# First attention's end rows placed between ScalarE's late weight units, and ten accumulating weight loads issued in the routing stage

**Profiler page.** The page is one execution under the profiler, slowest core; times in us unless marked ns, Lnnn a source line. Parts: engine busy times, 40 slices in busy tenths (PEclk is TensorE's granted clock), DMA queues, the critical chain, the costliest instruction groups (busy, mean ns, idle before and its releaser), DMA issues.

```text
span 808.3 us, 14731 instructions
## 1 busy us (share of the span) xinstructions
PE 717.1 (89%) x5217; PEld 654.2 (81%) x5217; DVE 544.0 (67%) x1278; ACT 342.7 (42%) x698; POOL 442.9 (55%) x532
## 2 busy tenths in 40 slices
PE   4887598985999993387899999999999999999996
PEld 2443357765999993286899999999999999999996
DVE  4999496885666663576767658677677676655533
ACT  2455334151666654145444443444344444533221
POOL 5889574016766632645366466366474663544532
PEclk9999797996999996578999999999999999999999
DMA  7789521244976693514202012021020010000000
GB/s 256 201 196 239 119 60 66 34 91 109 267 204 193 190 148 102 188 46 114 70 14 63 18 29 64 2 59 33 9 59 27 15 54 13 1 15 2 2 14 14
DMA packets 44599, 68.67 MB, mean 85 GB/s; under 512 B 7376, under 2 KB 32240, under 8 KB 44528
## 3 DMA queue, kind: packets, MB, share of 16 engines
q0 software_dynamic: 10080, 28.72, 16.6%
q1 hardware_dynamic: 34352, 38.97, 14.8%
q10 hardware_dynamic: 96, 0.04, 0.0%
HBM read 50.77 MB, written 14.84 MB: 81 GB/s over the span
## 4 chain that ended last, share of the span: by engine, by line
PE 52%; POOL 3%; DVE 3%; ACT 2%; issue 1%; POOLq 0%; DVEq 0%
PE psum L1417 19%; PE psum L1402 9%; PE psum L1449 9%; PE psum L1463 4%; PE psum L1435 3%; PE psum L1499 2%; PE psum L1489 2%; PE psum L1476 1%; POOL rows_back L1688 1%; PE psum L1537 1%; DVE lora_w_lo L1783 1%; PE psum L1517 1%; ACT lora_w_hi L1581 1%; PE psum L1507 1%; PE psum L1530 0%
## 5 line engine op out<-in xcount | busy, mean ns | idle before, releaser
L1708 POOL TENSOR_TENSOR hid<-hid,rw_sb 128x256 f32<-128x256 f32 x112 | 93.2, 832 | 152.6 <-DVE hid L1908 152.3
L1417 PE MATMUL psum<-am_hi,lora_w_hi 128*128 128x256 f32 x448 | 127.4, 284 | 2.0 <-DVE am_lo L1903 2.0
L1417 PE MATMUL psum<-am_hi,lora_w_lo 128*128 128x256 f32 x448 | 127.2, 284 | 0.0
L1417 PE MATMUL psum<-am_lo,lora_w_hi 128*128 128x256 f32 x448 | 127.1, 284 | 0.0
L1908 DVE TENSOR_TENSOR hid<-hid,psum 128x256 f32<-128x256 f32 x112 | 46.8, 419 | 115.5 <-ACT hid L1588 114.3
L1588 ACT ACTIVATE hid<-psum 128x256 f32<-128x256 f32 x112 | 42.4, 385 | 176.2 <-PE psum L1417 176.0
L1011 POOL DMA_INDIRECT rows_in<-y_scratch,slot_token x80 | 76.1, 952 | 36.2 <-issue 27.4
L1688 POOL DMA_INDIRECT rows_back<-slots_scratch,comb_idx x64 | 66.5, 1039 | 38.5 <-POOLq L702 22.9
L1417 PEld LDWEIGHTS psum<-am_hi,lora_w_hi 128*128 128x128 f32 x448 | 85.7, 191 | 2.2 <-POOL am_lo L1719 2.1
L1914 DVE TENSOR_TENSOR hid_lo<-hid,hid_hi 128x256 fp32r<-128x256 f32 x112 | 74.0, 682 | 19.5 <-ACT hid_hi L1594 14.4
L1417 PEld LDWEIGHTS psum<-am_hi,lora_w_lo 128*128 128x128 f32 x448 | 85.8, 192 | 0.0
(11 more groups left out here) (254 smaller groups left out, 2157.0 us busy)
## 6 DMA issues: line engine op xcount, KB each, us to landing
slots_scratch<-y_out SPq DMA_DIRECT2D x40, 256.0 KB, 3.8
stage<-in_moe_weights SPq DMA_DIRECT2D x18, 384.0 KB, 5.8
moe_w_lo<-in_moe_weights POOLq DMA_DIRECT2D x18, 384.0 KB, 6.6
lora_stage_early<-in_lora_weights SPq DMA_DIRECT2D x16, 384.0 KB, 3.7
x_sb<-in_x SPq DMA_DIRECT2D x4, 512.0 KB, 6.1
ctx_t<-in_ctx_t SPq DMA_DIRECT2D x4, 512.0 KB, 7.3
y_scratch<-y SPq DMA_DIRECT2D x8, 256.0 KB, 2.2
x_sb<-shared_out POOLq DMA_DIRECT2D x4, 512.0 KB, 5.0
```

The source lines that it names most:

```text
L1417: last = nc.tensor.matmul(x_banks[F % 2][:, w * GT:(w + 1) * GT], wp, ap, start=False, stop=(half == 1 and k == 2), skip_group_check=True)
L1708: nc.gpsimd.tensor_tensor(f[:, F % 2, k, :], f[:, F % 2, k, :], rw_sb[:, F // FB % 2, k, :], ALU.mult)\
```

**Starting point.**

| quantity | value |
|---|---|
| median of 3 runs | 812.98 us (809.97 to 813.65) |
| profiled execution, its own time | 810.05 us |
| span of its trace | 808.3 us |
| mean granted TensorE clock | 0.945 of full speed |
| TensorE busy | 717.1 us (89%) |
| VectorE busy | 544.0 us (67%) |
| GpSimd busy | 442.9 us (55%) |
| ScalarE busy | 342.7 us (42%) |

**Reference program.**

```python
x = x + _L0_xattn_ref(ctx, ctx, _layernorm(x), ssm_kernel, D, 8)   # 16 heads of 8, long convolution of k*v
x = x + _L0_ffn_ref(_layernorm(x), gate_weight, bias, gate_w, up_w, down_w, sh_gate_w, sh_up_w, sh_down_w)
x = x + _L1_xattn_ref(_layernorm(x), ctx, ctx)
x = x + _L1_ffn_ref(_layernorm(x), ...)
# _L0_xattn_ref
kv = jnp.einsum('bhil,bhjl->bijhl', k_, v_)
y = causal convolution of kv with ssm_kernel (by FFT)
out = jnp.einsum('bijhl,bhil->bjhl', y + kv * D, q_)
# _L0_ffn_ref: 16 experts of 128, top 4 in the best 2 of 4 groups, and a shared expert of 256
topk_weight, topk_idx = _route(hidden, gate_weight, bias)
act = silu(einsum('th,nfh->ntf', hidden, gate_w)) * einsum('th,nfh->ntf', hidden, up_w)
out = einsum('ntf,nhf,tn->th', act, down_w, weight_matrix) + _swiglu(hidden, sh_gate_w, sh_up_w, sh_down_w)
```

**Change tried.** ScalarE takes the first end rows behind weight unit 12 (of 0 to 17), units 13 to 15 behind those, the second end rows behind unit 15, and units 16 and 17 behind the second. GpSimd issues the accumulating loads of units 0 to 7 at steps 7, 10, ... 28 of the first attention; before, all 18 were issued there, at steps 5, 7, 9, 11, 12, 13, 14, 16, ... 28. The loads of units 8 to 17 are issued at the start of the routing stage, one after another on GpSimd, and TensorE waits for all ten ahead of the first routed gate and up products. No arithmetic is changed.

```diff
-LOWS_AT = {5 + 2 * k if k < 3 else 11 + 5 * (k - 3) // 4: k for k in range(FBLOCKS)}
+LOWS_EARLY = 8
+LOWS_AT = {7 + 3 * k: k for k in range(LOWS_EARLY)}
+SPLITS_FIRST, SPLITS_SECOND = 13, 16
...
-            sp.wait_ge(lo_split, 16 * (FBLOCKS - 1))
+            sp.wait_ge(lo_split, 16 * (LOWS_EARLY - 1))
...
-            for k in range(3, FBLOCKS):
+            splits_behind = {0: range(SPLITS_FIRST, SPLITS_SECOND), 1: range(SPLITS_SECOND, FBLOCKS)}
+            for k in range(3, SPLITS_FIRST):
                 weights_high(k)
             for e in range(FIRST_HALF):
                 end_rows(e)
                 x_columns(e)
                 x_high(e)
+                for k in splits_behind.get(e, ()):
+                    weights_high(k)
...
             sp.wait_ge(lora_staged, 16 * STAGE_SLOTS)
+            sp.wait_ge(later_lows, 16 * (FBLOCKS - LOWS_EARLY))
...
             def gate_up(q):
+                if q == 0:
+                    pe.wait_ge(later_lows, 16 * (FBLOCKS - LOWS_EARLY))
                 pe.wait_ge(xt_low, q + 1)
...
             last.then_inc(order_done, 1)
+            for k in range(LOWS_EARLY, FBLOCKS):
+                nc.gpsimd.dma_start(w_lo[:, W_ORDER[k], :], a["moe_weights"][W_ORDER[k]], accum_op=ALU.add)\
+                  .then_inc(later_lows, 16)
             for m in range(SHARED_STEPS):
                 if m % 2 == 0 and m >= 2:
                     add_rows(m // 2 - 1)
```

More of the change, by code:

```diff
@@ L718, in moe_phase @@
             "h_turned", "ht_high", "ht_low", "y_copied", "ctx_loaded"))
-        lora_staged = sem("lora_staged_early")
+        lora_staged, later_lows = sem("lora_staged_early"), sem("later_lows")
         block = s.enter_context(nc.Block())
```

**Effect.** New time over old: 0.9837, so faster.

The changed kernel took 797.94 us (median of 10 runs, 795.44 to 798.57), and the kernel before, measured with it, 810.4 us (806.89 to 813.65). The ratio is 0.9837, with a 95% interval of 0.9818 to 0.9857. The forecast was 801 us, between 797.5 and 805.5 us. The profiled execution of the changed kernel spans 796.4 us, against 808.3 us.

The account below looks back on a forecast made before the run. VectorE was taken to set the first attention's pace until TensorE's stop; 812.3 us, less 11.4 (stop) and 0.5 (fewer GpSimd loads), plus 0.5 (disturbed traffic), gave about 801 us, range 797.5 to 805.5 us.

Parts of the forecast that it names:

- the whole stop goes, 11.4 us: First attention, TensorE at the first end rows ahead of step 22: VectorE's loss of 11.38 us there vanishes entirely.
- it lay on the path: First attention: everything up to the routing table hangs on this chain, so the 11.4 us saved count in the kernel's time.
- fewer loads on GpSimd bring little, 0.5 us: First attention: with fewer accumulating loads on GpSimd the gain is only 0.5 us, as VectorE is the limit.
- the weight stream stays as it was: First attention, ScalarE: unit 12 still ends at 72.2 us, and the end rows follow it, done at about 76.4 us.
- the ten loads fit into idle time: Routing stage: the moved loads cost GpSimd about 12 us, where it sat idle for 13.93 us ahead of its first addition.
- the 0.5 us for disturbed traffic: Routing stage: the ten moved loads disturb other traffic, a loss of 0.5 us in the sum.
- The strongest way to the other side: First routed product: loads landing serially, 6.6 us each, delay it from about 194 to 207 us; total about 814 us.
- The spacing of 2.5 us: Loads before the change: issued every 2.5 us or so and landed in 6.6 us each.
- the argument that they overlap: Accumulating loads: issued closer together than their landing time, so they overlap, which speaks against their landing one after another.
- the time taken for the kernel before, 812.3 us: Whole kernel: starting level of the sum, roughly between the median and the profiled execution.

**Why the prediction came near, and where it was wrong.**

The main cause of the measured gain is that TensorE's stop of 11.8 us in the first attention is gone, and that nothing takes its place. The two halves of the change share it: the end rows moved ahead, and the ten loads moved out. ScalarE wrote the first end rows (the finished rows that TensorE has to transpose before it can go on) only behind all 18 weight units, at 88 us, though their scale and shift were ready at 75.2 us. After the change VectorE's product of that step began 12.2 us sooner, with no idle time before it, and the attention's 32 steps took 88.6 us instead of 100.9 us. The kernel went from 810.4 to 797.94 us.

**That the whole stop goes, 11.4 us, was right.** The rows were done at 75.6 us, where 76.4 us was forecast. That it lay on the path was right too: the table that routes tokens to experts, for which all of the attention is needed, stood 13.6 us sooner. But this needed both halves of the change, as the next point shows.

**That fewer loads on GpSimd bring little, 0.5 us, as VectorE is the limit, was wrong.** This is the step that failed. It was read from the steps ahead of the stop, where VectorE, which multiplies and reduces in each step, indeed had almost no gaps. Behind the stop, GpSimd's load issues cost little before only because the stop had left it time. With the end rows moved and the loads left where they were, the kernel took 802.89 us, and TensorE waited 9.1 us for GpSimd's products kv. The last ten of the 32 steps took 31.8 us instead of 27.0 us. With thirteen loads in the attention at their old steps and only the other five moved out it took 796.87 us, and those steps 27.0 us again. The loads in steps 23 to 28 were therefore worth some 5 us once the stop was gone, and not 0.5 us. Whether by their issue or by GpSimd's wait for a weight unit's split (2.11 us) was not separated. That the sum came out near is in part luck: both halves of the change were made together, and the 11.4 us assumed a limit that only the second half made true.

**That the weight stream stays as it was, with unit 12 done at 72.2 us, was wrong.** It was done at 67.2 us, as the plain loads that feed ScalarE's splits came sooner with fewer accumulating loads beside them. With the ten loads moved alone, and the end rows still behind all units, the plain loads' median landing fell from 5.8 to 3.9 us, all units were split by 79.3 us instead of 88.0 us, the stop shrank from 11.8 to 4.4 us, and the kernel took 799.4 us against 809.37 us before. So the loads, forecast at 0.5 us, were the larger half: alone they gave 10.0 us by the medians, and the end rows alone 6.5 us. In the traces the halves shorten the attention by 8.1 and 7.1 us alone, and by 12.3 us together, not by 15.2 us, since they act on the same stop.

**That the ten loads fit into idle time was right, and the 0.5 us for disturbed traffic was not seen in the stage they went to.** The routing stage took 45.8 us in both kernels, with a DMA share of 0.84 instead of 0.35. The strongest way to the other side, loads that land one after another and hold up the first routed product, did not come about: all ten were issued within 9.0 us, the longest landing was 17.9 us, and all had landed some 25 us ahead of the first routed product. The spacing of 2.5 us that was read for the loads before holds only within bursts; 18 loads from 25.0 to 104.5 us are 4.7 us apart on average. Both are below the landing time of 6.6 us, so the argument that they overlap stood.

**The clock had no term of its own.** In the kernel before, TensorE stood still from 77.2 to 89.1 us and the mean granted clock there was 0.70, so that the matmuls just behind the stop ran at the half level (1.2 GHz): two matmuls of 512 columns took 1.91 us together there and 1.02 to 1.13 us in the changed kernel. This part was in the sum unseen, as the 11.4 us were VectorE's idle time, which ended only behind these slow matmuls. Further on, from the last transposes to the scores, the changed kernel took 15.2 us at 0.80 instead of 16.5 us at 0.73, another 1.4 us. Behind the table, two profiles of the changed kernel took 625.4 and 622.8 us, against 623.7 us before. These two have the attention and the routing in common to about 0.1 us and still differ by 2.7 us in span; in the stretch from 150 to 175 us behind the table the granted clock was 0.64 in the first and 0.80 in the second. The Trainium skill, "TensorE: Matmul & The Clock Gate", section "Part 1: The HAM clock gate", says that the throttled level is the default and that activity releases it, and that the cost of getting there varies between runs of the same kernel. The two profiles agree with that.

**The level of the forecast was 3 us high.** About 1.9 us of that is the time taken for the kernel before, 812.3 us, where ten runs gave a median of 810.4 us. The other 1.1 us is the gain, 12.5 us by the medians instead of 11.4 us.

**What stays open.** Without the ten late loads the kernel took 793.85 us, with as long a routing stage, and the difference lay behind the routing table: 619.2 us. With the ten loads in place but reading zeros, so that the same values were multiplied as without them, it took 797.1 us, which points to the loads and not to the values. But the intervals of those two ratios overlap (0.9738 to 0.9848 and 0.9791 to 0.989), the changed kernel run again took 795.72 us, only 1.9 us more, and no wait in the traces names a cause. In the seven traces with all loads the part behind the table took 621.2 to 625.4 us, a spread of 4.2 us at equal work, and 619.2 us lies 2.0 us below the lowest of them. The granted clock of the 175.4 us behind the table was 0.88 in that run and 0.84 to 0.87 in the others.

**What to carry to other kernels.**

When a stop is removed, ask of every engine which of its costs the stop had been hiding: here some 5 of 12 us came back as waits for GpSimd when the stop went alone. Two halves of a change that act on the same wait don't add up, so each is worth a run alone before its gain is booked. Work with a distant deadline, such as a load whose data is wanted some 50 us later, belongs in a stage where its issuing engine is idle, and moving it can also speed up other loads that shared the DMA engines with it.

**What the runs showed of the hardware that was not expected.**

A record of GpSimd beside a load's issue is longer than the work it stands for. The group of its kv products, before and after, in the costliest groups of the page:

```profile
L325 POOL TENSOR_TENSOR kv<-ctx_t 128x1024 f32<-128x1024 f32 (+2 forms) x48 | 64.4, 1506 | 4.5 <-PE psum L443 4.5
```

```profile
L327 POOL TENSOR_TENSOR kv<-ctx_t 128x1024 f32<-128x1024 f32 (+2 forms) x48 | 57.4, 1288 | 10.8 <-PE psum L448 10.8
```

The same 48 instructions have 57.4 us instead of 64.4 us, with ten loads fewer among them. It looks as if each load slowed the products beside it, but the timeline before shows records that overlap:

```profile
57.69 1.20 POOL L290 DMA_DIRECT2D moe_w_lo<-in_moe_weights  x1
58.29 2.52 POOL L325 TENSOR_TENSOR kv<-ctx_t 128x1024 f32<-128x1024 f32 x1
60.13 1.53 POOL L290 DMA_DIRECT2D moe_w_lo<-in_moe_weights  x1
```

The product starts 0.6 us into the load's record, and the next load starts 1.84 us after the product did, which is the length of a product with no load ahead of it (1.89 us at 20.85 us). Counted from the load at 53.68 us to the end of the product at 66.06 us, four loads and the products of five steps took 12.4 us; the products have 3 x 1.89 + 2 x 1.61 = 8.9 us where no load is near. That leaves 0.9 us for a load in all, which is an estimate from these spans. All of GpSimd's busy time was 442.9 us before and 442.0 us after: the loads moved, and the work did not shrink.

Ten accumulating loads of 384 KB issued back to back overlap: the longest took 17.9 us to land, and not ten times the median of 6.6 us that spaced ones showed before. In the kernel whose ten late loads read zeros, where the profile lists them by themselves, their median was 11.3 us.
